# Gates of the dense experts: broadcast from DRAM by DMA instead of by a matrix product, and half of the low halves on POOL

## The edit

The gates stay in fp32. In `attention1` the three DVE operations that split them are gone; TensorE transposes them with an fp32 product, ACT copies the transposed block to `cwT`, and SP stores it to a DRAM tensor `cw_rows` with one row for each expert. In `experts1` SP loads the gates of each step by two DMAs, each of which repeats one row of 512 tokens (2 KB) over 64 partitions, into one of 8 buffers; the `sel` matmul is gone, and `multiply` reads the gate from SBUF where it read PSUM. The product and its halves have 8 buffers instead of 4, the down projection follows 4 steps behind instead of 3, and the low halves of odd steps are made on POOL, those of even steps on DVE as before. The tile CWT, the constant `sel` and its load are gone.

```diff
-        cw, low, parts = sb("cw", [P, 2, E1]), sb("low", [P, 2, E1]), sb("parts", [P, 2, 2 * E1], F16)
+        cw, cwT = sb("cw", [P, 2, E1]), sb("cwT", [E1, 2, P])
...
-            sp.dma_start(g.sel[:, :], g.d_sel).then_inc(sel_in, 16)
-            pipeline(sp, [(0, load_weights)], NB, 2)
-            sp.wait_ge(sel_in, 16)
+
+            def store_cw(h, p):
+                b = 2 * h + p
+                sp.wait_ge(cwT_ready, b + 1)
+                sp.dma_start(g.cw_rows[:, ds(P * b, P)], cwT[:, p, :]).then_inc(cw_stored[p], 16)
+            pipeline(sp, [(0, load_weights), (8, store_cw)], NB, 10)
+            for p in range(2):
+                sp.wait_ge(cw_stored[p], 16 * (NB // 2))
...
-                    elif part == 7:
-                        wait_free(dve, parts_turned, b, 2)
-                        st(V.tensor_copy(parts[:, p, 0:E1], cw[:, p, :]))
-                    elif part == 8:
-                        st(V.tensor_tensor(low[:, p, :], cw[:, p, :], parts[:, p, 0:E1], ALU.subtract))
-                    else:
-                        V.tensor_scalar(parts[:, p, E1:2 * E1], low[:, p, :], 2048.0, None, ALU.mult).then_inc(parts_ready, 1)
...
             def cw_copy(h, p):
                 b = 2 * h + p
-                act.wait_ge(parts_turned, b + 1)
-                A.activation(g.CWT[:, ds(b, 1), :].rearrange("p a t -> p (a t)"), psG16[:, 0:P], ACT.Copy).then_inc(cwT_ready, 1)
+                act.wait_ge(cw_turned, b + 1)
+                if not (isinstance(b, int) and b < 2):
+                    act.wait_ge(cw_stored[p], 16 * h)
+                A.activation(cwT[:, p, :], psG[0:E1, 0:P], ACT.Copy, scale=H_SCALE).then_inc(cwT_ready, 1)
...
-            def turn_parts(h, p):
-                b = 2 * h + p
-                pe.wait_ge(parts_ready, b + 1)
+            def turn_cw(h, p):
+                b = 2 * h + p
+                pe.wait_ge(cw_steps, 7 * b + 7)
                 wait_free(pe, cwT_ready, b, 1)
-                T.transpose(psG16[:, 0:P], parts[:, p, :], g.ident16[:, :]).then_inc(parts_turned, 1)
+                T.matmul(psG[0:E1, 0:P], cw[:, p, :], ident, start=True, stop=True).then_inc(cw_turned, 1)
...
-        LAG = 3
+        LAG = 4
...
+        BUF = 8
...
+        act_out, shared_out, hid = sb("act_out", [P, 2, N]), sb("shared_out", [F1, N]), sb("hid1", [P, BUF, N])
+        hid_hi, hid_lo, gate = sb("hid_hi", [P, BUF, N], F16), sb("hid_lo", [P, BUF, N], F16), sb("gate1", [P, BUF, N])
...
-            with sp.Fori(0, NG) as i:
+
+            def load_gate(i, f):
+                if not (first(i) and f < BUF):
+                    sp.wait_ge(hid_ready, i * NFT + f - BUF + 1)
+                for k in range(2):
+                    sp.dma_start(gate[F1 * k:F1 * k + F1, f % BUF, :],
+                                 g.cw_rows[2 * f + k, ds(i * N, N)].partition_broadcast(F1)).then_inc(gate_in[f % BUF], 16)
+
...
+            def group(i):
+                for f in range(NFT):
+                    load_gate(i, f)
+                    if f == TURN + 2 + BUF and not first(i):
+                        store(i - 1)
+            group(0)
+            with sp.Fori(1, NG) as i:
...
             def up(i, f):
-                x_hi, x_lo, weight = (x[:, ds(i * LOTS, LOTS), :].rearrange("p b t -> p (b t)") for x in (g.XT_hi, g.XT_lo, g.CWT))
-                if f < NFT:
-                    if not (first(i) and f < 2):
-                        pe.wait_ge(hid_ready, i * NFT + f - 1)
-                    T.matmul(psW[f % 2][:, :], g.sel[:, P * f:P * f + P], weight, start=True, stop=True)
+                x_hi, x_lo = (x[:, ds(i * LOTS, LOTS), :].rearrange("p b t -> p (b t)") for x in (g.XT_hi, g.XT_lo))
...
                 if f == 0 and not first(i):
                     pe.wait_ge(sum_ready, i)
                 if f < NFT:
-                    pe.wait_ge(low_ready, i * NFT + f + 1)
+                    pe.wait_ge(low_ready[f % 2], i * (NFT // 2) + f // 2 + 1)
...
-                    T.matmul(psO[:, :], g.W1_hi[:, at:at + P], hid_hi[:, f % 4, :], start=f == 0, stop=False)
-                    T.matmul(psO[:, :], g.W1_lo[:, at:at + P], hid_hi[:, f % 4, :], start=False, stop=False)
-                    T.matmul(psO[:, :], g.W1_hi[:, at:at + P], hid_lo[:, f % 4, :], start=False, stop=False).then_inc(down_done, 1)
...
+        @block.gpsimd
+        def _(pool):
+            def low(i, f):
+                pool.wait_ge(high_ready, i * NFT + f + 1)
+                nc.gpsimd.tensor_tensor(hid_lo[:, f % BUF, :], hid[:, f % BUF, :], hid_hi[:, f % BUF, :], ALU.subtract).then_inc(low_ready[1], 1)
+
+            def group(i):
+                for f in range(1, NFT, 2):
+                    low(i, f)
+            with pool.Fori(0, NG) as i:
+                group(i)
...
             def multiply(i, f):
                 dve.wait_ge(silu_ready, i * NS + f + 1)
-                if not (first(i) and f < 4):
-                    dve.wait_ge(low_ready, i * NFT + f - 3)
-                V.tensor_tensor(hid[:, f % 4, :], psW[f % 2][:, :], act_out[:, f % 2, :], ALU.mult).then_inc(hid_ready, 1)
+                dve.wait_ge(gate_in[f % BUF], 32 * (i * (NFT // BUF) + f // BUF + 1))
+                if not (first(i) and f < BUF):
+                    dve.wait_ge(low_ready[f % 2], i * (NFT // 2) + (f - BUF) // 2 + 1)
+                V.tensor_tensor(hid[:, f % BUF, :], gate[:, f % BUF, :], act_out[:, f % 2, :], ALU.mult).then_inc(hid_ready, 1)
 
             def low(i, f):
                 dve.wait_ge(high_ready, i * NFT + f + 1)
-                V.tensor_tensor(hid_lo[:, f % 4, :], hid[:, f % 4, :], hid_hi[:, f % 4, :], ALU.subtract).then_inc(low_ready, 1)
+                V.tensor_tensor(hid_lo[:, f % BUF, :], hid[:, f % BUF, :], hid_hi[:, f % BUF, :], ALU.subtract).then_inc(low_ready[0], 1)
...
-                    if f >= 1:
+                    if f % 2 == 1:
...
+    g.cw_rows = nc.dram_tensor("cw_rows", (E1, NB * P), F32, kind="Internal").ap()
```

More of the change, by code:

```diff
@@ L974, in attention1 @@
         en, sig, ws, wsum = sb("en", [P, 2, E1]), sb("sig", [P, 2, E1]), sb("ws", [P, 2, E1]), sb("wsum", [P, 2, 1])
-        cw, low, parts = sb("cw", [P, 2, E1]), sb("low", [P, 2, E1]), sb("parts", [P, 2, 2 * E1], F16)
+        cw, cwT = sb("cw", [P, 2, E1]), sb("cwT", [E1, 2, P])
         stage = sb("stage", [P, 2, W_PART])
         weights_in, w_hi_ready, w_split = [sem("weights_in_even"), sem("weights_in_odd")], sem("w_hi_ready"), sem("w_split")
-        sel_in = sem("sel_in")
+        cw_stored = [sem("cw_stored_even"), sem("cw_stored_odd")]
         psA, psB, psC, psD, psE = g.bank[0], g.bank[1], g.bank[2], g.bank[3], [g.bank[4], g.bank[5]]
-        psG16 = g.bank[6].bitcast(F16)
+        psG = g.bank[6]
         gathered = [sem("gathered_even"), sem("gathered_odd")]
@@ L989, in attention1 @@
         xn3T_ready, xn3T_kept, aff_done, en_ready, top_steps, cw_steps = sem("xn3T_ready"), sem("xn3T_kept"), sem("aff_done"), sem("en_ready"), sem("top_steps"), sem("cw_steps")
-        parts_ready, parts_turned, cwT_ready = sem("parts_ready"), sem("parts_turned"), sem("cwT_ready")
+        cw_turned, cwT_ready = sem("cw_turned"), sem("cwT_ready")
         block = ctx.enter_context(nc.Block())
@@ L1180, in work @@
                     b = 2 * h + p
-                    st = Steps(dve, cw_steps, 9, b, part)
+                    st = Steps(dve, cw_steps, 7, b, part)
                     if part == 0:
@@ L1198, in work @@
                         st(V.reciprocal(wsum[:, p, :], wsum[:, p, :]))
-                    elif part == 6:
+                    else:
+                        wait_free(dve, cw_turned, b, 2)
                         st(V.tensor_scalar(cw[:, p, :], ws[:, p, :], wsum[:, p, :], None, ALU.mult))
-                    elif part == 7:
-                        wait_free(dve, parts_turned, b, 2)
-                        st(V.tensor_copy(parts[:, p, 0:E1], cw[:, p, :]))
-                    elif part == 8:
-                        st(V.tensor_tensor(low[:, p, :], cw[:, p, :], parts[:, p, 0:E1], ALU.subtract))
-                    else:
-                        V.tensor_scalar(parts[:, p, E1:2 * E1], low[:, p, :], 2048.0, None, ALU.mult).then_inc(parts_ready, 1)
                 return work
             pipeline(dve, [(0, copy_slots), (3, maximum), (2, x2_norm), (6, choose(0)), (7, weights(6)), (3, negative), (6, choose(1)),
-                           (7, weights(7)), (1, combine(0)), (5, x3_norm), (6, choose(2)), (7, weights(8)), (1, combine(1)),
+                           (1, combine(0)), (5, x3_norm), (6, choose(2)), (1, combine(1)),
                            (6, weights(0)), (6, choose(3)), (4, residual), (3, sum_inverse), (6, weights(1)), (1, x2_statistics),
-                           (3, p_copy), (1, x2_variance), (4, x3_statistics), (6, weights(2)), (7, weights(9)), (2, weights_low),
+                           (3, p_copy), (1, x2_variance), (4, x3_statistics), (6, weights(2)), (2, weights_low),
```

(54 more changed lines are left out.)

## The computation

```python
def _L1_ffn_ref(x, centroids, expert_biases, Ws_up, Ws_down, W_up, W_down):
    ...
    shared = jax.nn.silu(xf @ Ws_up) @ Ws_down
    aff = xf @ centroids.T
    biased = aff + expert_biases
    _, idx = jax.lax.top_k(biased, TOP_K)
    sel = jnp.take_along_axis(aff, idx, axis=1)
    w = jax.nn.sigmoid(sel)
    w = w / (jnp.sum(w, axis=-1, keepdims=True) + 1e-08)
    cw = jnp.zeros((T, E), dtype=x.dtype).at[jnp.arange(T)[:, None], idx].add(w)
    h = jax.nn.silu(jnp.einsum('td,edf->etf', xf, W_up))
    y = jnp.einsum('etf,efd->etd', h, W_down)
    routed = jnp.einsum('etd,te->td', y, cw)
    return (shared + routed).reshape(B, S, D)
```

## Where the time went without the edit

| | before |
|---|---|
| time, median of 3 runs | 1359.17 us (1358.99 to 1359.57) |
| span of the profiled execution | 1356.7 us |
| busy PE, DVE, ACT, POOL | 1179.6, 1056.1, 817.5, 454.6 us |
| `attention1` | about 765 to 935 us of the span |
| `experts1` | about 940 to 1357 us of the span |
| HBM read, written | 30.86, 11.60 MB |

### Its profile

The page is one execution under the profiler, slowest core; times in us unless marked ns, Lnnn a source line. Parts: engine busy times, 40 slices in busy tenths (PEclk is TensorE's granted clock), DMA queues, the critical chain, the costliest instruction groups (busy, mean ns, idle before and its releaser), DMA issues. The chain is left out here.

```text
span 1356.7 us, 31930 instructions
## 1 busy us (share of the span) xinstructions
PE 1179.6 (87%) x6576; PEld 718.0 (53%) x6577; DVE 1056.1 (78%) x3477; ACT 817.5 (60%) x1901; POOL 454.6 (34%) x661
## 2 busy tenths in 40 slices
PE   3899898999985299999995777777999999999998
PEld 1566666666664166666663655554444444444443
DVE  3789889988886466666664999998888888888886
ACT  2888888888884143434332433444777777777775
POOL 3567787777776200000003866662000000000000
PEclk9999555555555699999997555555999999999999
DMA  6111111111100111111112111110000000000000
GB/s 167 36 40 44 34 46 46 33 43 46 33 11 26 43 36 39 35 37 37 37 37 76 51 40 43 39 43 7 1 9 1 8 8 0 8 8 0 8 8 8
DMA packets 57789, 42.99 MB, mean 32 GB/s; under 512 B 7761, under 2 KB 54801, under 8 KB 57617
## 3 DMA queue, kind: packets, MB, share of 16 engines
q1 hardware_dynamic: 53248, 33.05, 8.8%
q0 software_dynamic: 4352, 8.92, 2.1%
q10 hardware_dynamic: 144, 0.52, 0.1%
HBM read 30.86 MB, written 11.60 MB: 31 GB/s over the span
## 5 line engine op out<-in xcount | busy, mean ns | idle before, releaser
L1486 DVE TENSOR_TENSOR hid<-psum,act_out 128x512 f32<-128x512 f32 x256 | 177.0, 691 | 68.9 <-ACT act_out L1449 68.9
L1449 ACT ACTIVATE act_out<-psum 128x512 f32<-128x512 f32 x256 | 152.9, 597 | 108.6 <-PE psum L1398 102.8
L1490 DVE TENSOR_TENSOR hid_lo<-hid,hid_hi 128x512 f16<-128x512 f32 x256 | 174.6, 682 | 5.1 <-ACT hid_hi L1455 5.1
L1016 POOL DMA_INDIRECT got<-ys,idx x64 | 67.2, 1049 | 302.7 <-DVE idx L1047 283.6
L1455 ACT ACTIVATE hid_hi<-hid 128x512 f16<-128x512 f32 x256 | 159.1, 621 | 0.0
L849 ACT ACTIVATE xtT<-psum 128x128 f32<-128x128 f32 x72 | 20.0, 278 | 175.2 <-PE psum L874 175.2
L942 DVE TENSOR_TENSOR hid<-y,z 128x512 f32<-128x512 f32 x72 | 49.8, 692 | 72.4 <-ACT y L855 72.4
L1387 PE MATMUL psum<-CWT,sel 128*128 (+1 forms) x256 | 97.6, 381 | 1.1 <-PEq L959 0.6
L1406 PE MATMUL psum<-hid_hi,W_hi 128*128 128x512 f16 x256 | 97.1, 379 | 0.5 <-DVE hid_lo L1490 0.5
L1396 PE MATMUL psum<-XT_hi,W_hi 128*128 (+1 forms) x256 | 97.5, 381 | 0.0
L1397 PE MATMUL psum<-XT_hi,W_lo 128*128 (+1 forms) x256 | 97.5, 381 | 0.0
(11 more groups left out here) (252 smaller groups left out, 3037.1 us busy)
## 6 DMA issues: line engine op xcount, KB each, us to landing
xt<-xs SPq DMA_DIRECT2D x72, 64.0 KB, 1.8
ys<-yt SPq DMA_DIRECT2D x72, 64.0 KB, 1.5
w_up<-in_w_up SPq DMA_DIRECT2D x32, 128.0 KB
b_row<-in_b_row SPq DMA_DIRECT2D x32, 128.0 KB, 3.4
stage<-in_w SPq DMA_DIRECT2D x32, 128.0 KB, 2.1
X<-in_x SPq DMA_DIRECT2D x4, 512.0 KB, 7.0
w_down<-in_w_down SPq DMA_DIRECT2D x32, 64.0 KB
out_x<-res SPq DMA_DIRECT2D x8, 256.0 KB, 2.3
```

What stands on the lines that cost most here:

```text
L1449: nc.scalar.activation(to, psU[f % 3][0:rows, :], ACT.Silu, scale=1 / (X_SCALE * W_SCALE)).then_inc(silu_ready, 1)
L1486: V.tensor_tensor(hid[:, f % 4, :], psW[f % 2][:, :], act_out[:, f % 2, :], ALU.mult).then_inc(hid_ready, 1)
L1490: V.tensor_tensor(hid_lo[:, f % 4, :], hid[:, f % 4, :], hid_hi[:, f % 4, :], ALU.subtract).then_inc(low_ready, 1)
```

## A guess before measuring

TensorE was taken to pace the dense experts, with DVE and POOL largely excluding each other after the change, and DVE to bound attention1. Terms -22 - 8 - 14 + 4 = -40 us gave 1319 us, range 1292 to 1348 us.

## On the chip

New time over old: 1.0147, so slower.

The changed kernel took 1379.1 us (median of 4 runs, 1377.5 to 1380.2) against 1359.28 us before (median of 4): ratio 1.0147, 95% interval 1.0132 to 1.0161. It is 1.5% slower, well clear of the interval. The profiled execution has a span of 1377.6 us.

The account below looks back on a forecast made before the run.

Parts of the forecast that it names:

- 30 us gained in the dense experts: Dense experts: 0.17 us gained on 128 pairs of steps, 22 us, plus some 8 us from shared-expert TensorE work between groups.
- 14 us gained in attention1: Attention1, DVE taken as bound: three 0.2 us operations leave each of 32 blocks, about 0.45 us after overlap: 14 us.
- 4 us lost at the seam: Between attention1 and dense experts: last store to DRAM and first gate load precede the first multiply, 4 us lost.
- the way to a slower kernel: Dense experts: 67 MB of gate loads at 167 GB/s take 402 us against 386, giving 1365 us; slower had chance 0.11.
- A pair of steps: Dense experts: two steps take 2.85 us with partial overlap of DVE and POOL, against 3.02 us before.
- full exclusion of VectorE and POOL: Dense experts: three DVE operations (1.92 us) and one POOL operation (1.16 us) never overlap, 3.08 us for two steps.

## Review

### Why the prediction was wrong

The prediction was 1319 us, range 1292 to 1348; 1379 us were measured. It summed 30 us gained in the dense experts, 14 us gained in attention1, 4 us lost at the seam between them, and nothing for the gate traffic, which it named only as the way to a slower kernel. "Stage" here is the time from the first to the last multiply by the gate in the dense experts.

**The main cause: each load of the gates reads one 2 KB row of DRAM 64 times, such loads came at only about 170 GB/s, and that set the pace of the dense experts.** Each step of two experts fetches 256 KB of repeated gates, 67 MB in all. In the changed kernel this moved at 166 to 168 GB/s with the 16 DMA engines 84 to 96% busy in the steady part of the stage, a load landed 6.9 us after its issue, and the multiply idled 61 us for it. The stage took 414.4 us where it took 401.9 us before, although a seventh of TensorE's products had gone. Loading the same number of bytes in the same packets to the same partitions, but from 64 different rows that lie one behind the other, took the kernel from 1368.3 us (the changed kernel beside it) to 1327.2 us: the 2 KB packets fell from 181 to 84 ns in the median, the stage from 404.2 to 361.4 us, and 191 GB/s came through with the engines 66% busy. SP issued as many loads there, so their number is not the cause.

Halving the loads gave the same 1327.2 us, and it shows that a repeated row is not slow in itself: each load still read one row 64 times, but at 99 GB/s its packets took 84 ns too and it landed in 2.9 us. The packets became slow where more was asked for than came. Two other edits moved the stage little: writing every second of all 128 partitions instead of 64 neighbouring ones (397.4 us) and taking POOL out (401.0 us), against 401.5 us for the unchanged dense experts in the same group of runs. Why the repeated reading is limited, in the DRAM or on the way from it, no run here shows, nor whether 64 scattered rows would come as fast as 64 neighbouring ones.

**The step that failed** was to put the gate traffic at nothing in the sum. The prediction had its price: 67 MB at the 167 GB/s of the first slice of the page before, 402 us, and 1365 us with the other terms. It kept that as an unlikely case and gave no reason. The runs show the traffic as the limit: it cost 43 us of the stage (404.2 against 361.4 us). That the rate came out almost exactly is luck. The first slice holds other loads, and its 167 GB/s is a mean over a stretch in which the engines were 62% busy; where they were busy throughout, 290 GB/s and more moved in most of it. It was no measure of what rows read 64 times over reach. The first 34 us of the kernel before, in 40 slices (busy tenths of the DMA engines, GB/s):

```profile
DMA  0089997999999999999437120015421156641000
GB/s 0 0 145 426 398 191 279 387 340 345 293 292 289 290 290 292 294 299 297 123 115 209 52 89 27 0 54 132 152 57 64 53 164 122 42 65 12 0 0 0
```

**The pace without that wall was near the forecast, in part by luck.** A pair of steps was put at 2.85 us, a guess between TensorE's 2.60 us and 3.08 us in full exclusion of VectorE and POOL. From one multiply to the second after it the median was 3.02 us before, 2.77 us with half the gate loads or with distinct rows, and 2.59 us with half the loads and all low halves on VectorE. The collision is real: the multiply takes 1049 ns in the mean beside POOL and 688 ns when the low halves are all on VectorE, and moving them there then gained 14.7 us (1327.2 to 1312.5 us). The Trainium skill, page "SBUF — State Buffer", section "Who interferes with whom", says that a VectorE instruction with two SBUF inputs contends with a GpSimd instruction that reads SBUF; these runs agree, with those numbers. But as long as the gate loads held the pace, taking POOL out gained nothing (401.0 against 401.5 us). The 1327 us without the wall lie so near the forecast because two misses partly cancel: the stage was 41 us shorter than before where 30 were forecast, and attention1 came out 20 us worse.

**Attention1 gained nothing; it lost 6.1 us.** The prediction took VectorE, busy 37.6 of 40 us, for the bound and booked the three operations that left it at 14 us. The stretch from the first to the last score product went from 187.0 to 193.1 us while VectorE's busy time fell to 35.5 of 40 us and TensorE's rose from 29.7 to 31.3 us, at half clock (granted 0.50, 1.2 GHz). The change had put an fp32 product there, 0.69 us of TensorE a block. With the gates turned by one fp16 product, 0.32 us a block, and all else as in the changed kernel the stretch took 182.2 us: 10.9 us less, 0.35 us a block, nearly all of the difference between the two products. So the fp32 product cost 10.9 us, and the rest of the change, three operations gone and a store added, was worth 4.8 us. The forecast had no term for that product at all. Neither engine is busy all the time, so a ring in which TensorE, ACT and VectorE wait for each other fits these numbers; which waits close it was not shown.

**The seam was right**: from the last score product to the first multiply took 3.8 us more, 4 us forecast, and the first multiply idled 8.4 us for its first gate load.

With the parts beside each other: -1.7 ahead of attention1, +6.1 in it, +3.8 at the seam, +12.5 in the dense experts and +0.2 at the end are the 20.9 us by which the profiled span grew.

### What to carry to other kernels

Before a matrix product that repeats data over partitions is traded for a DMA that does, price the load by its own kind: bytes per step against the rate that repeated reads of one row reached (here about 170 GB/s), not against the rate of other loads, and put that price into the sum. The sign to look for was a DMA share of 92% at only 166 GB/s with landings of 6.9 us, where the same loads at half the number landed in 2.9 us. VectorE's share of 94% in attention1 did not make it the bound; where operations of several engines wait for each other, count what the change adds on the other engines as well as what it removes. And an edit to the second limit shows its worth only once the first is gone: POOL cost nothing beside the slow loads and 14.7 us without them.

### What was not expected of the hardware

A 2 KB packet took 181 ns in the median when every load read one row 64 times and the loads were asked for faster than they came. It took 84 ns when the same kind of load came half as often, and 84 ns when the loads read 64 rows each, at 191 GB/s where the repeated ones reached 166 to 178. The repeated loads also repeated less well from one group of runs to another: the changed kernel took 1379 us in one and 1368 us in another, 10.2 of the 10.8 us in the dense experts, while the kernel before stayed within 1 us.
